# Hybrid layer on eight cores: the convolution's affine half is written back into its PSUM bank

## The chip, the cores and the metric

One Trainium2 chip; the program runs on 8 cores, one batch element of the input on each, with no traffic between them. The metric is device time in microseconds of the slowest core. The engines have these names: PE (TensorE), DVE (VectorE), ACT (ScalarE), POOL (GpSimd), SP (SyncE, which here issues all DMAs).

## The reference

A layer norm and residual around four parts in a row: a diagonal state-space layer, a ternary linear layer, a Mamba-like block, and the ternary linear layer again. The change lies in the Mamba-like block:

```python
xz = x @ W_in                                   # [.., 1024] x [1024, 4096]
x_branch, z_branch = jnp.split(xz, 2, axis=-1)  # 2048 channels each
xc = conv1d_depthwise_causal(x_branch, conv_w) + conv_b   # 4 taps
x_conv = jax.nn.silu(xc)
dt_low, Bm, Cm = split(x_conv @ W_x)            # 64, 16, 16
dt = sigmoid(dt_low @ W_dt + b_dt) * (DT_MAX - DT_MIN) + DT_MIN
def step(h, inp):                               # over the sequence, 16 states a channel
    h = exp(dt_t * A) * h + (dt_t * x_t) * B_t
    y_t = sum(h * C_t)
y = (ys + x_conv * D_param) * jax.nn.silu(z_branch)
return y @ W_out
```

The sequence has 4096 places on each core. The affine half of the title is half the biased convolution, xc/2: SiLU is computed as (tanh(xc/2) + 1) * (xc/2).

## The kernel before

The sequence is cut into 8 chunks `c` of 512 places. Channels lie on partitions: 2048 channels are 16 blocks `j` of 128, and two blocks are a pair `p` (8 pairs a chunk). The inner work is the state recurrence: for every chunk, pair and state `n` (16) one step, 8 x 8 x 16 = 1024 steps. A step is

- `u` on DVE (L963), the product of v = dt * x_conv (PSUM, 128x1024) and the broadcast row of B, written to PSUM;
- `s` on DVE (L975), two scans of 128x512, one for each block of the pair (jj = 0 and 1), into the ring in SBUF;
- `e` on ACT (L778), exp(dt * A) for the two scans of the next step;
- `z` on POOL (L828), the product of both states with the broadcast row of C, SBUF to SBUF; it waits for the second scan;
- `zs` on PE (L664), which adds `z` into ps_y through an identity matrix;
- `cc` on ACT (L783), which keeps the last column of the states for the next chunk.

Once a pair come `v` on DVE (L954, both inputs in SBUF, output in PSUM), `dm`, `dh`, `ds` (PE L644, ACT L763 and L767: the pair's dt), `zm`, `zt`, `g` (PE L650, ACT L789, DVE L980: the gate, of which `g` is a product of an SBUF and a PSUM operand), `dx` (PE L659) and two `yg` (DVE L990, which read ps_y).

All other work of the next and the previous chunk is laid between these steps. Each step has two slots, one behind each scan, 32 a pair and 256 a chunk; `heavy_table` says in which slots the convolution of chunk c + 1 is made while chunk c runs. For block j, with s = 142 + 4 j:

- slot s: `ix`, eight matmuls of the projection (PE L623), and `hl` (POOL)
- slot s + 1: `xb`, the cast of it to SBUF (ACT L738)
- slot s + 2: `ho` (POOL) and `cv`, four matmuls with diagonal matrices, the convolution (PE L632)
- slot s + 3: `ct`, the tanh, and `ci`, the affine half (ACT L744, L747)
- slot s + 5: `xc`, the SiLU product (DVE L946), which is kept for the recurrence of the next chunk.

Chunk 0 has no steps beside it: its 16 blocks are made one after the other in a lead-in. Chunk 7 prepares nothing, so there are 7 x 16 = 112 blocks inside steps.

Each engine runs its own instructions in the one global order that `order` yields, and waits on semaphores (`after`). Two PSUM banks, ps_a and ps_b (`BANK`), serve everything except v, u and y. `banks` hands them out along the global order: a stage that needs a bank takes the one that has been free for longer, and waits for the stage that frees it, named in `EMPTIED` (for `cv` that is `ci`, for `zm` it is `g`, for `dm` it is `dh`, for `ix` it is `xb`).

Of the kernel before, what the change touches and what calls it, by code (L numbers as in the profile page):

```python
# [7 lines left out]
F32 = mybir.dt.float32  # L8
BF16 = mybir.dt.bfloat16
AF = mybir.ActivationFunctionType  # L10
ALU = mybir.AluOpType
# [6 lines left out]
TC = 512  # L18
# [15 lines left out]
def put(tl, slot, *stages):  # L34
    tl.setdefault(slot, []).extend(stages)
# [67 lines left out]
def heavy_table(tl, c, t):  # L103

    for j in range(NJ):
        s = t + 4 * j
        put(tl, s - 5, ("wx", c, j), ("dg", c, j))
        put(tl, s, ("ix", c, j), ("hl", c, j))
        put(tl, s + 1, ("xb", c, j))
        put(tl, s + 2, ("ho", c, j), ("cv", c, j))  # L110
        put(tl, s + 3, ("ct", c, j), ("ci", c, j))
        put(tl, s + 5, ("xc", c, j))
    t = t + 4 * NJ + 2
    for j in range(NJ):
        put(tl, t + j // 2, ("xd", c, j))
    put(tl, t + 9, ("dl", c))
    put(tl, t + 11, ("bo", c))
# [50 lines left out]
def order(nch):  # L168
# [69 lines left out]
    "oa": lambda c, h, b: ("or", c, h, b), "fm": lambda c, w, b, h: ("fr", c, w, b, h),  # L238
    "tp": lambda c, w, b: ("te", c, w, b), "xp": lambda c: ("xs", c),
    "ya": lambda c, b, h: ("ra", c, b, h), "ix": lambda c, j: ("xb", c, j),  # L240
    "cv": lambda c, j: ("ci", c, j), "xd": lambda c, j: ("dl", c),
    "dm": lambda c, p, jj: ("dh", c, p, jj), "zm": lambda c, p, jj: ("g", c, p, jj),
}

# [50 lines left out]
def build_nc(L):  # L295
# [4 lines left out]
    bank, before = banks(seq)  # L300
# [28 lines left out]
    sb = lambda name, shape, dt: stack.enter_context(nc.sbuf_tensor(name, shape, dt))  # L329
# [13 lines left out]
    s_xln = [sb("s_xln%d" % i, [128, DM], BF16) for i in range(2)]  # L343
    s_junk = sb("s_junk", [128, DM], BF16)
    s_cth = [sb("s_cth%d" % i, [128, TC], F32) for i in range(2)]
    s_cli = [sb("s_cli%d" % i, [128, TC], F32) for i in range(2)]
    s_zg = [sb("s_zg%d" % i, [128, TC], F32) for i in range(2)]
    s_dg = [sb("s_dg%d" % i, [128, 4 * 128], BF16) for i in range(2)]
    s_dd = [sb("s_dd%d" % i, [128, 128], F32) for i in range(2)]
# [18 lines left out]
    s_cbh = sb("s_cbh", [128, NJ], F32)  # L368
# [4 lines left out]
    s_konst = sb("s_konst", [128, 5], F32)  # L373
# [5 lines left out]
    BANK = [psum("ps_a", TC), psum("ps_b", TC)]  # L379

    S = lambda name: stack.enter_context(nc.semaphore(name))
    sem = {k: S("t_" + k) for k in sorted({lane(st) for st in seq})}
# [4 lines left out]
    def after(*st):  # L387

        name, value = done[st]
        return sem[name], value  # L390
# [11 lines left out]
    XC = lambda c, j: tile(s_xc, (NJ * c + j) % NXC)  # L402
# [12 lines left out]
    with stack:  # L415
        with nc.Block() as block:
# [251 lines left out]
            def _(act):  # L668
# [4 lines left out]
                for st in seq:  # L673
                    k = st[0]
                    if k == "sm":
                        _, c, w, b = st
# [6 lines left out]
                    elif k == "sq":  # L683
                        _, c, w, b = st
# [9 lines left out]
                    elif k == "ln":  # L694
                        _, c, w = st
                        act.wait_ge(*after("l3", c, w))
                        act.activation(stat(w, 5), stat(w, 4), AF.Ln, bias=s_konst[:, 0:1]).then_inc(sem[k], 1)
                    elif k == "rs":
                        _, c, w = st
                        act.wait_ge(*after("ln", c, w))  # L700
                        act.activation(stat(w, 6), stat(w, 5), AF.Exp, scale=s_konst[:, 1:2]).then_inc(sem[k], 1)
                    elif k == "app":
                        _, c, w, b = st
# [6 lines left out]
                    elif k == "te":  # L710
                        _, c, w, b = st
# [13 lines left out]
                    elif k == "hab":  # L725
                        c = st[1]
# [5 lines left out]
                    elif k == "xb":  # L732
                        _, c, j = st
# [5 lines left out]
                    elif k == "ct":  # L739
                        _, c, j = st  # L740
                        act.wait_ge(*after("cv", c, j))
                        if c or j >= 2:
                            act.wait_ge(*after("xc", *((c, j - 2) if j >= 2 else (c - 1, NJ + j - 2))))
                        act.activation(s_cth[j % 2][:, :], BANK[bank["cv", c, j]][:, :], AF.Tanh, bias=s_cbh[:, j:j + 1], scale=s_konst[:, 2:3]).then_inc(sem[k], 1)  # L744
                    elif k == "ci":
                        _, c, j = st
                        act.activation(s_cli[j % 2][:, :], BANK[bank["cv", c, j]][:, :], AF.Identity, bias=s_cbh[:, j:j + 1], scale=s_konst[:, 2:3]).then_inc(sem[k], 1)  # L747
                    elif k == "dl":
                        c = st[1]
                        act.wait_ge(*after("xd", c, NJ - 1))  # L750
                        if c:
                            act.wait_ge(*after("dm", c - 1, NP - 1, 1))
                            act.wait_ge(*after("bo", c - 1))
                        ps = BANK[bank["xd", c, 0]]
                        act.copy(s_dlow[:, :], ps[0:DTR, :])
                        act.copy(s_bc[:, :], ps[DTR:96, :]).then_inc(sem[k], 1)
                    elif k == "dh":
                        _, c, p, jj = st
                        j = 2 * p + jj
                        act.wait_ge(*after("dm", c, p, jj))  # L760
                        if c or p >= 2:
                            act.wait_ge(*after("v", *((c, p - 2) if p >= 2 else (c - 1, NP + p - 2))))
                        act.activation(tile(s_dt[p % 2], jj), BANK[bank["dm", c, p, jj]][:, :], AF.Tanh, bias=s_bdth[:, j:j + 1], scale=s_konst[:, 2:3]).then_inc(sem[k], 1)  # L763
                    elif k == "ds":
                        _, c, p, jj = st
                        act.wait_ge(*after("dh", c, p, jj))
                        act.activation(tile(s_dt[p % 2], jj), tile(s_dt[p % 2], jj), AF.Identity, scale=s_konst[:, 3:4], bias=s_konst[:, 4:5]).then_inc(sem[k], 1)  # L767
                    elif k == "e":
                        _, c, p, n, jj = st
                        s = step_no(c, p, n)  # L770
                        a = NST * (2 * p + jj) + n
                        if s == 0:
                            act.wait_ge(*after("wc", 11))
                        if n == 0:
                            act.wait_ge(*after("ds", c, p, jj))
                        if s >= 2:
                            act.wait_ge(*after("s", *step(s - 2), jj))
                        act.activation(DA(s, jj), tile(s_dt[p % 2], jj), AF.Exp, scale=s_Aneg[:, a:a + 1]).then_inc(sem[k], 1)  # L778
                    elif k == "cc":
                        _, c, p, n = st  # L780
                        act.wait_ge(*after("s", c, p, n, 1))
                        a = 2 * (NST * p + n)
                        act.copy(s_Hcar[:, a:a + 2], H(step_no(c, p, n))[:, :, TC - 1]).then_inc(sem[k], 1)  # L783
                    elif k == "zt":
                        _, c, p, jj = st
                        act.wait_ge(*after("zm", c, p, jj))
                        if c or p:
                            act.wait_ge(*after("yg", *pair_before(c, p), jj))
                        act.activation(s_zg[jj][:, :], BANK[bank["zm", c, p, jj]][:, :], AF.Tanh, scale=s_konst[:, 2:3]).then_inc(sem[k], 1)  # L789
# [41 lines left out]
            def _(v):  # L831
# [19 lines left out]
                for j in range(KD):  # L851
                    d = v.tensor_single_scalar(s_xc[:, 2048 + 128 * j:2048 + 128 * (j + 1)], s_ident[:, :], s_Da[:, j:j + 1], ALU.mult)
# [14 lines left out]
                for st in seq:  # L867
# [66 lines left out]
                    elif k == "xc":  # L934
# [5 lines left out]
                        if NJ * c + j >= NXC:  # L940
# [2 lines left out]
                            v.wait_ge(*after("v", co, jo // 2))  # L943
                            v.wait_ge(*after("dx", co, jo // 2, jo % 2))
                            v.wait_ge(*after("xd", co, jo))
                        v.scalar_tensor_tensor(XC(c, j), s_cth[j % 2][:, :], 1.0, s_cli[j % 2][:, :], ALU.add, ALU.mult).then_inc(sem[k], 1)  # L946
                    elif k == "v":
                        _, c, p = st
                        v.wait_ge(*after("ds", c, p, 1))
# [77 lines left out]
```

## Time and profile before

| | us |
|---|---|
| median of 3 runs | 5078.68 |
| lowest, highest | 5071.66, 5191.59 |
| span of the profiled execution, slowest core (2) | 5076.5 |
| spans of the 8 cores | 5049.0 to 5076.5 |
| DVE busy | 4323.0 (85%) |
| PE busy | 3664.1 (72%) |
| POOL busy | 2559.8 (50%) |
| ACT busy | 2534.9 (50%) |

The span is from the first to the last instruction of the program and is 2.2 us under the median time. The profiled execution has no other time of its own. A busy share is a mean over the whole span; the first 300 us are lead-in, in which DVE does little.

### The profile page before, as it was taken

How to read it: one execution, taken by the hardware profiler on the slowest of the kernel's cores; microseconds unless marked ns; L12 is line 12 of the kernel's file. 1: busy time of each engine (PE TensorE's matmuls, PEld its weight loads, DVE VectorE, ACT ScalarE, POOL GpSimd, SP SyncE). 2: the span in 40 equal slices, each digit the busy share in tenths (PEclk: the TensorE clock that was granted, in tenths of full speed). 3: DMA queues.
4: the chain of work that ended last, by engine and by line, in shares of the span. 5: the costliest groups of instructions: out<-in, count | busy, mean ns of one | idle time of the engine just before them, and what ended most of it. 6: DMA issues, size and time to landing. Idle time of an engine off the chain costs nothing.

```text
span 5076.5 us, 60465 instructions; the slowest of 8 cores (5049.0 to 5076.5 us)
## 1 busy us (share of the span) xinstructions
PE 3664.1 (72%) x11266; PEld 1479.5 (29%) x11266; DVE 4323.0 (85%) x4213; ACT 2534.9 (50%) x4445; POOL 2559.8 (50%) x1297
## 2 busy tenths in 40 slices
PE   3266787867877787776878678777777768786667
PEld 1022332333323332332323233223323333232222
DVE  4069898899888998899988998989988999889995
ACT  3145653465535564456544655356644655443332
POOL 1235555455555455555554555554555555545552
PEclk8699898998988899999989999899999999899888
DMA  7755576667655465565646566565755647555453
GB/s 232 228 115 150 153 184 140 175 132 171 152 162 168 131 185 151 151 158 147 175 144 164 145 175 153 161 164 138 182 151 154 159 141 179 149 157 157 129 141 107
DMA packets 423006, 800.95 MB, mean 158 GB/s; under 512 B 47408, under 2 KB 85552, under 8 KB 415664
## 3 DMA queue, kind: packets, MB, share of 16 engines
q1 hardware_dynamic: 422640, 797.09, 59.0%
q14 instruction: 261, 2.14, 0.2%
q8 instruction: 105, 1.72, 0.1%
HBM read 745.01 MB, written 51.90 MB: 157 GB/s over the span
## 4 chain that ended last, share of the span: by engine, by line
DVE 39%; PE 25%; issue 22%; DMA 4%; POOL 4%; ACT 3%; DVEq 2%; SPq 1%; ACTq 0%; POOLq 0%
DVE s_ring L975 18%; DVE ps_u L963 16%; PE ps_y L664 9%; POOL s_ring L828 3%; PE ps_b L614 2%; PE ps_a L614 2%; DVE ps_v L954 2%; DMA s_ring<-Win 2%; PE ps_b L650 2%; PE ps_a L650 1%; PE ps_y L659 1%; PE ps_b L638 1%; DVE s_yg L990 1%; PE ps_b L605 1%; PE ps_a L605 1%
## 5 line engine op out<-in xcount | busy, mean ns | idle before, releaser
L828 POOL TENSOR_TENSOR s_ring<-s_ring 128x1024 f32<-128x1024 f32 x1024 | 2467.2, 2409 | 2218.5 <-DVE s_ring L975 2126.0
L664 PE MATMUL ps_y<-s_ring,s_ident 128*128 128x512 f32 x4096 | 2188.8, 662 | 929.6 <-POOL s_ring L828 927.5
L975 DVE TENSOR_TENSOR_SCAN s_ring<-s_ring,s_Hcar,ps_u 128x512 f32<-128x512 f32 x1792 | 2217.5, 1270 | 218.1 <-DVE ps_u L963 185.8
L778 ACT ACTIVATE s_ring<-s_dt,s_Aneg 128x512 f32<-128x512 f32 x2048 | 1449.3, 718 | 940.2 <-DVE s_ring L975 938.0
L664 PEld LDWEIGHTS ps_y<-s_ring,s_ident 128*128 128x128 f32 x4096 | 781.9, 205 | 2031.5 <-issue 2004.0
L963 DVE TENSOR_TENSOR ps_u<-ps_v,s_ring 128x1024 f32<-128x1024 f32 x1024 | 1260.1, 1231 | 86.3 <-DVE ps_v L954 10.9
L659 PE MATMUL ps_y<-s_xc,s_dd 128*128 128x512 f32 x256 | 198.9, 922 | 211.3 <-DVE s_yg L990 209.7
L975 DVE TENSOR_TENSOR_SCAN s_ring<-s_ring,ps_u 128x512 f32<-128x512 f32 x256 | 300.3, 1209 | 32.7 <-DVE ps_u L963 27.6
L783 ACT COPY s_Hcar<-s_ring 128x2 f32<-128x2 f32 x896 | 165.6, 185 | 154.0 <-DVE s_ring L975 153.4
L693 ACT ACTIVATE s_junk<-s_x 128x1024 bf16<-128x1024 f32 x128 | 134.6, 1052 | 195.2 <-DVE s_x L932 101.7
L623 PE MATMUL ps_b<-s_xm,s_winx 128*128 128x512 bf16 x624 | 150.9, 386 | 110.6 <-DMA s_winx<-win_t 101.2
L946 DVE SCALAR_TENSOR_TENSOR s_xc<-s_cth,s_cli 128x512 f32<-128x512 f32 x128 | 85.8, 670 | 159.7 <-ACT s_cli L747 159.7
L659 PEld LDWEIGHTS ps_y<-s_xc,s_dd 128*128 128x128 f32 x256 | 62.8, 271 | 323.5 <-issue 323.5
L789 ACT ACTIVATE s_zg<-ps_b,s_konst 128x512 f32<-128x512 f32 x62 | 42.6, 687 | 228.6 <-PE ps_b L650 228.6
L789 ACT ACTIVATE s_zg<-ps_a,s_konst 128x512 f32<-128x512 f32 x66 | 45.3, 687 | 217.4 <-PE ps_a L650 217.4
L605 PE MATMUL ps_b<-s_w,s_xw 128*128 128x512 bf16 x512 | 124.0, 386 | 13.3 <-DVE s_x L927 8.5
L605 PE MATMUL ps_a<-s_w,s_xw 128*128 128x512 bf16 x512 | 122.3, 382 | 13.0 <-DVE s_x L927 9.4
L650 PE MATMUL ps_a<-s_xm,s_winz 128*128 128x512 bf16 x528 | 127.7, 386 | 0.0
L806 POOL CAST s_yg<-s_ring 128x4096 bf16<-128x4096 f32 x12 | 43.2, 3600 | 165.1 <-DMA s_ring<-Win 140.6
L614 PE MATMUL ps_b<-s_w,s_yg 128*128 128x512 bf16 x512 | 122.0, 383 | 5.0 <-DMA s_w<-wlin_t 3.4
L738 ACT CAST s_xbs<-ps_b 128x512 bf16<-128x512 f32 x78 | 45.5, 583 | 155.4 <-PE ps_b L623 155.4
L954 DVE TENSOR_TENSOR ps_v<-s_dt,s_xc 128x1024 f32<-128x1024 f32 x64 | 107.9, 1686 | 16.7 <-ACT s_dt L767 16.7
(145 smaller groups left out, 2869.9 us busy)
## 6 DMA issues: line engine op xcount, KB each, us to landing
s_ring<-bcr SPq DMA_DIRECT2D x2048, 256.0 KB, 4.2
s_w<-wlin_t SPq DMA_DIRECT2D x48, 1024.0 KB, 7.4
s_winx<-win_t SPq DMA_DIRECT2D x128, 256.0 KB, 4.8
s_winz<-win_t SPq DMA_DIRECT2D x128, 256.0 KB, 5.2
s_x<-x SPq DMA_DIRECT2D x32, 512.0 KB, 7.8
s_ring<-Win SPq DMA_DIRECT2D x8, 2048.0 KB, 17.9
park<-s_x SPq DMA_DIRECT2D x32, 512.0 KB, 5.0
s_dg<-cdiag SPq DMA_DIRECT2D x128, 128.0 KB, 4.4
```

Source lines behind the costliest of these rows:

```text
L605: last = pe.matmul(ps[:, :], s_xw[:, TC * i + 128 * b:TC * i + 128 * (b + 1)], tile(s_w[h], i), start=(i == 0), stop=(i == KD - 1))
L614: last = pe.matmul(ps[:, :], s_yg[:, TC * (KD * e + i) + 128 * b:TC * (KD * e + i) + 128 * (b + 1)], tile(s_w[e], i), start=(e == 0 and i ...
L623: last = pe.matmul(ps[:, :], s_wx[j % 2][:, 128 * i:128 * (i + 1)], tile(s_xm[c % 2], i), start=(i == 0), stop=(i == KD - 1))
L650: last = pe.matmul(ps[:, :], s_wz[jj][:, 128 * i:128 * (i + 1)], tile(s_xm[c % 2], i), start=(i == 0), stop=(i == KD - 1))
L659: pe.matmul(tile(ps_y, jj), s_dd[jj][:, :], XC(c, 2 * p + jj), start=True, stop=False).then_inc(sem[k], 1)
L664: last = pe.matmul(tile(ps_y, jj), s_ident[:, :], Z(step_no(c, p, n))[:, jj, :], start=False, stop=(n == NST - 1))
L778: act.activation(DA(s, jj), tile(s_dt[p % 2], jj), AF.Exp, scale=s_Aneg[:, a:a + 1]).then_inc(sem[k], 1)
L783: act.copy(s_Hcar[:, a:a + 2], H(step_no(c, p, n))[:, :, TC - 1]).then_inc(sem[k], 1)
L828: pool.tensor_tensor(Z(s), H(s), both(CB(s)), ALU.mult).then_inc(sem[k], 1)
L954: v.tensor_mul(pair(ps_v, 0), pair(s_dt[p % 2], 0), pair(s_xc, i // 2)).then_inc(sem[k], 1)
L963: v.tensor_mul(pair(ps_u, 0), pair(ps_v, 0), both(BB(s))).then_inc(sem[k], 1)
L975: v.tensor_tensor_scan(H(s)[:, jj, :], DA(s, jj), tile(ps_u, jj), s_Hcar[:, a:a + 1] if c else 0.0, ALU.mult, ALU.add).then_inc(sem[k], 1)
```

## The change

`ci` writes its result over the PSUM bank from which it reads, instead of into the SBUF tile `s_cli`, which goes. Since `ct` reads the same bank, `ci` now waits for `ct`. `xc` reads the bank. The bank is therefore handed back by `xc` instead of `ci`, and `xc` moves one slot forward, from s + 5 to s + 4.

```diff
@@ heavy_table
         put(tl, s + 3, ("ct", c, j), ("ci", c, j))
-        put(tl, s + 5, ("xc", c, j))
+        put(tl, s + 4, ("xc", c, j))
@@ EMPTIED
-    "cv": lambda c, j: ("ci", c, j), "xd": lambda c, j: ("dl", c),
+    "cv": lambda c, j: ("xc", c, j), "xd": lambda c, j: ("dl", c),
@@ tiles
-    s_cli = [sb("s_cli%d" % i, [128, TC], F32) for i in range(2)]
@@ scalar, stage ci
-                        act.activation(s_cli[j % 2][:, :], BANK[bank["cv", c, j]][:, :], AF.Identity, bias=s_cbh[:, j:j + 1], scale=s_konst[:, 2:3]).then_inc(sem[k], 1)
+                        act.wait_ge(*after("ct", c, j))
+                        act.activation(BANK[bank["cv", c, j]][:, :], BANK[bank["cv", c, j]][:, :], AF.Identity, bias=s_cbh[:, j:j + 1], scale=s_konst[:, 2:3]).then_inc(sem[k], 1)
@@ vector, stage xc
-                        v.scalar_tensor_tensor(XC(c, j), s_cth[j % 2][:, :], 1.0, s_cli[j % 2][:, :], ALU.add, ALU.mult).then_inc(sem[k], 1)
+                        v.scalar_tensor_tensor(XC(c, j), s_cth[j % 2][:, :], 1.0, BANK[bank["cv", c, j]][:, :], ALU.add, ALU.mult).then_inc(sem[k], 1)
```

DVE, the last step of pair 5 in chunk 3, where block 11 of chunk 4 is made (L963 is `u`, L975 the scans, L946 `xc`, L954 `v` of the next pair). Before:

```order
L963 TENSOR_TENSOR ps_u<-ps_v,s_ring 128x1024 [waits t_bB3,t_s]
L975 SCALAR_TENSOR_TENSOR s_ring<-s_ring,s_Hcar,ps_u 128x512 [waits t_e,t_u,t_z,t_cc]
L975 SCALAR_TENSOR_TENSOR s_ring<-s_ring,s_Hcar,ps_u 128x512 [waits t_e]
L946 SCALAR_TENSOR_TENSOR s_xc<-s_cth,s_cli 128x512 [waits t_ct,t_ci,t_v,t_dx,t_xd]
L954 TENSOR_TENSOR ps_v<-s_dt,s_xc 128x1024 [waits t_ds,t_xc,t_u]
L963 TENSOR_TENSOR ps_u<-ps_v,s_ring 128x1024 [waits t_bB0,t_v,t_s]
```

The same place after the change:

```order
L963 TENSOR_TENSOR ps_u<-ps_v,s_ring 128x1024 [waits t_bB3,t_s]
L975 SCALAR_TENSOR_TENSOR s_ring<-s_ring,s_Hcar,ps_u 128x512 [waits t_e,t_u,t_z,t_cc]
L946 SCALAR_TENSOR_TENSOR s_xc<-s_cth,ps_b 128x512 [waits t_ct,t_ci,t_v,t_dx,t_xd]
L975 SCALAR_TENSOR_TENSOR s_ring<-s_ring,s_Hcar,ps_u 128x512 [waits t_e]
L954 TENSOR_TENSOR ps_v<-s_dt,s_xc 128x1024 [waits t_ds,t_xc,t_u]
L963 TENSOR_TENSOR ps_u<-ps_v,s_ring 128x1024 [waits t_bB0,t_v,t_s]
```

`xc` has moved from behind the second scan to ahead of it, and `v` now follows that scan.

PE, around the projection of block 8 of chunk 4, in chunk 3, pair 5, states 6 to 8 (L664 is `zs`, L644 `dm`, L623 `ix`, L632 `cv`; a wait for t_z is for POOL's `z`). Before:

```order
L632 MATMUL ps_b<-s_xbs1,s_dg1 128x512 [waits t_ci,t_dg1,t_hl,t_xb]
L632 MATMUL ps_b<-s_xbs1,s_dg1 128x512 x3
L664 MATMUL ps_y<-s_ring,s_ident 128x512 [waits t_z]
L644 MATMUL ps_a<-s_dlow,s_wdt 128x512 [waits t_xb,t_dl,ready]
L623 MATMUL ps_b<-s_xm0,s_winx0 128x512 [waits t_ci,t_wx0,t_te]
L623 MATMUL ps_b<-s_xm0,s_winx0 128x512 x7
...
L644 MATMUL ps_a<-s_dlow,s_wdt 128x512 [waits t_dh,t_dl,ready]
L632 MATMUL ps_b<-s_xbs0,s_dg0 128x512 [waits t_xb,t_dg0,t_hl]
```

The same place after the change, where the lines up to the removed tile's keep their numbers and those below stand one line higher:

```order
L631 MATMUL ps_b<-s_xbs1,s_dg1 128x512 [waits t_xc,t_dg1,t_hl,t_xb]
L631 MATMUL ps_b<-s_xbs1,s_dg1 128x512 x3
L663 MATMUL ps_y<-s_ring,s_ident 128x512 [waits t_z]
L643 MATMUL ps_a<-s_dlow,s_wdt 128x512 [waits t_xb,t_dl,ready]
L622 MATMUL ps_b<-s_xm0,s_winx0 128x512 [waits t_xc,t_wx0,t_te]
L622 MATMUL ps_b<-s_xm0,s_winx0 128x512 x7
...
L643 MATMUL ps_a<-s_dlow,s_wdt 128x512 [waits t_dh,t_dl,ready]
L631 MATMUL ps_b<-s_xbs0,s_dg0 128x512 [waits t_xb,t_dg0,t_hl]
```

The sequence is the same; the two waits for `ci` have become waits for `xc` of the block before.

## Rows read from the trace of the kernel before

**Rows 1.** The page: busy us and share of the span by engine, instructions.

```profile
PE 3664.1 (72%) x11266; PEld 1479.5 (29%) x11266; DVE 4323.0 (85%) x4213; ACT 2534.9 (50%) x4445; POOL 2559.8 (50%) x1297
```

**Rows 2.** Timeline of DVE, chunk 3, pair 5: start, duration (both us), line, operation.

```profile
2472.22 2.45 DVE L975 TENSOR_TENSOR_SCAN s_ring<-s_ring,s_Hcar,ps_u 128x512 f32<-128x512 f32 x2 [0.24 <-DVE ps_u L963]
2474.58 0.67 DVE L946 SCALAR_TENSOR_TENSOR s_xc<-s_cth,s_cli 128x512 f32<-128x512 f32 x1
2475.16 1.23 DVE L963 TENSOR_TENSOR ps_u<-ps_v,s_ring 128x1024 f32<-128x1024 f32 x1
2476.64 2.45 DVE L975 TENSOR_TENSOR_SCAN s_ring<-s_ring,s_Hcar,ps_u 128x512 f32<-128x512 f32 x2 [0.24 <-DVE ps_u L963]
2479.19 1.23 DVE L963 TENSOR_TENSOR ps_u<-ps_v,s_ring 128x1024 f32<-128x1024 f32 x1
2480.66 2.45 DVE L975 TENSOR_TENSOR_SCAN s_ring<-s_ring,s_Hcar,ps_u 128x512 f32<-128x512 f32 x2 [0.24 <-DVE ps_u L963]
```

**Rows 3.** Groups by line: count, busy us, mean ns, idle time before and its cause.

```profile
L946 DVE SCALAR_TENSOR_TENSOR s_xc<-s_cth,s_cli 128x512 f32<-128x512 f32 x128 | 85.8, 670 | 159.7 <-ACT s_cli L747 159.7
...
L980 DVE SCALAR_TENSOR_TENSOR s_zg<-s_zg,ps_a 128x512 f32<-128x512 f32 x66 | 44.4, 672 | 30.9 <-ACT s_zg L789 30.9
...
L954 DVE TENSOR_TENSOR ps_v<-s_dt,s_xc 128x1024 f32<-128x1024 f32 x64 | 107.9, 1686 | 16.7 <-ACT s_dt L767 16.7
```

**Rows 4.** Timeline of DVE, first and second scan of a step with `yg` between.

```profile
2518.77 1.28 DVE L975 TENSOR_TENSOR_SCAN s_ring<-s_ring,s_Hcar,ps_u 128x512 f32<-128x512 f32 x1 [0.24 <-DVE ps_u L963]
2519.97 1.26 DVE L990 SCALAR_TENSOR_TENSOR s_yg<-s_zg,ps_y 128x512 bf16<-128x512 f32 x2
2521.15 1.27 DVE L975 TENSOR_TENSOR_SCAN s_ring<-s_ring,s_Hcar,ps_u 128x512 f32<-128x512 f32 x1
```

**Rows 5.** The line of `v`: durations in ns, shortest, median and longest.

```profile
L954 DVE TENSOR_TENSOR ps_v<-s_dt,s_xc x64: 1205/1209/3385, 297.3 to 4936.7; 128x1024 f32<-128x1024 f32 x64
```

**Rows 6.** Timeline of DVE and POOL, end of chunk 3, pair 4.

```profile
2435.67 0.67 DVE L946 SCALAR_TENSOR_TENSOR s_xc<-s_cth,s_cli 128x512 f32<-128x512 f32 x1
...
2435.96 2.58 POOL L828 TENSOR_TENSOR s_ring<-s_ring 128x1024 f32<-128x1024 f32 x1 [1.54 <-ACT s_xbs L738]
...
2436.25 3.38 DVE L954 TENSOR_TENSOR ps_v<-s_dt,s_xc 128x1024 f32<-128x1024 f32 x1
...
2439.81 1.23 DVE L963 TENSOR_TENSOR ps_u<-ps_v,s_ring 128x1024 f32<-128x1024 f32 x1 [0.17 <-DVE ps_v L954]
```

**Rows 7.** Timeline of DVE at another `v`.

```profile
2655.11 2.45 DVE L975 TENSOR_TENSOR_SCAN s_ring<-s_ring,s_Hcar,ps_u 128x512 f32<-128x512 f32 x2 [0.24 <-DVE ps_u L963]
2657.48 1.21 DVE L954 TENSOR_TENSOR ps_v<-s_dt,s_xc 128x1024 f32<-128x1024 f32 x1
```

**Rows 8.** Timeline of ACT: `dh` and `ds`, then `ct` and `ci` of block 8.

```profile
2475.77 0.78 ACT L763 ACTIVATE s_dt<-ps_a,s_bdth,s_konst 128x512 f32<-128x512 f32 x1 [0.70 <-PE ps_a L644]
2476.64 0.81 ACT L767 ACTIVATE s_dt<-s_dt,s_konst 128x512 f32<-128x512 f32 x1
...
2478.07 0.76 ACT L744 ACTIVATE s_cth<-ps_b,s_cbh,s_konst 128x512 f32<-128x512 f32 x1
2478.73 0.76 ACT L747 ACTIVATE s_cli<-ps_b,s_cbh,s_konst 128x512 f32<-128x512 f32 x1
```

**Rows 9.** Timeline of DVE and ACT, block 0 of chunk 1.

```profile
620.17 2.33 DVE L975 TENSOR_TENSOR_SCAN s_ring<-s_ring,ps_u 128x512 f32<-128x512 f32 x2 [0.24 <-ACT s_ring L778]
620.73 0.76 ACT L747 ACTIVATE s_cli<-ps_a,s_cbh,s_konst 128x512 f32<-128x512 f32 x1
...
622.42 0.67 DVE L946 SCALAR_TENSOR_TENSOR s_xc<-s_cth,s_cli 128x512 f32<-128x512 f32 x1
```

**Rows 10.** Timeline of PE: projection of block 8 of chunk 4.

```profile
2471.37 1.90 PE L623 MATMUL ps_b<-s_xm,s_winx 128*128 128x512 bf16 x8
```

**Rows 11.** Timeline of DVE and PE in the lead-in.

```profile
242.96 0.69 DVE L946 SCALAR_TENSOR_TENSOR s_xc<-s_cth,s_cli 128x512 f32<-128x512 f32 x1 [2.99 <-ACT s_cli L747]
...
243.92 1.02 PE L632 MATMUL ps_a<-s_xbs,s_dg 128*128 128x512 bf16 x4 [0.94 <-ACT s_xbs L738]
```

## Prediction

> **What bounds the kernel now.** I first read the totals: the vector engine (DVE) is busy 4323 of 5076.5 us, 85%, more than any other engine [rows 1]. The empty part is mostly the lead-in; the first `v` stands at 297.3 us [rows 5]. From there on the vector engine runs one step after another: a product `u`, a scan for the first half of the pair, a scan for the second half. A step with nothing else in it takes 4.02 us from one `u` to the next (2475.16 to 2479.19) and its only idle time is the 0.24 us in which a scan waits for its own `u` [rows 2]. So a change counts where it adds to or takes from the vector engine's sequence inside the steps. The activation engine (ACT) and POOL are at 50%, PE at 72%: they matter only where the vector engine would have to wait for them.
>
> The edited work, `xc`, is one vector instruction of 670 ns, 128 times in all: 16 in the lead-in, which wait for ACT anyway, and 112 inside steps. All its waits add up to 159.7 us [rows 3], and the 16 of the lead-in make up the whole of it.
>
> **Term 1: the operand.** `xc` reads one PSUM operand in place of its second SBUF operand. The nearest row is `g` (L980): same operation and size, one operand in SBUF, one in PSUM, 672 ns against 670 ns [rows 3]. I take no cost. Bounds: the row's 2 ns x 128 = +0.3 us, and nothing below.
> Against the change speaks a rule of the Trainium skill (VectorE: DVE Perf Modes, section "The TRN2 errata — SBUF-src ops pay a fixed extra latency per instruction"): VectorE's fixed part is 120 cycles with a PSUM source and 58 from SBUF. By it `xc` would take 62 cycles more, 65 ns at 0.96 GHz, an estimate of 8.3 us over 128, and the sum below would be +4.8 in place of -3.5 us; the two rows do not show the difference.
>
> **Term 2: the place of xc in the step.** The table moves `xc` one half-step forward: from behind the second scan to between the two scans. Behind the second scan it stands where `u` would have to wait for that scan's end, and part of it is free: from the scan pair's start to the next `u` it is 2.94 us with `xc` (2472.22 to 2475.16) and 2.55 without (2476.64 to 2479.19), so it costs 0.39 us [rows 2]. Between the scans there is nothing to hide it. The row for that place is the two `yg` products between two scans: 2.38 us from scan to scan (2518.77 to 2521.15) where scan to next instruction alone is 1.20 (2518.77 to 2519.97), so 1.18 for two, 0.59 each [rows 4]. That is +0.20 us for each `xc`. It applies to 98 of the 112; the other 14 are term 3. 98 x 0.20 = **+19.6 us**. Bounds: 0 if the scans hide it after all, +22 if all 112 pay.
>
> **Term 3: the stall of v.** Once per pair the vector engine runs `v`, the only large product with both inputs in SBUF. All 64 take 107.9 us [rows 3], 1686 ns in the mean, but the shortest and the median are 1.21 us and the longest 3.38 [rows 5]: (107.9 - 64 x 1.21) / 2.17 = 14 slow ones. One of these is at 2436.25, right behind an `xc`; POOL's product `z`, which waits for the second scan, started at 2435.96, while `xc` still ran, and ended at 2438.54; `v` ended 1.09 us after that [rows 6]. A quick one is at 2657.48, directly behind a scan: it starts before POOL has heard of the scan's end [rows 7]. So with `xc` between them POOL wins the race and `v` waits out POOL's product. `xc` stands there in slot 31 of a pair, that is for j = 3 and 11: twice in each of the 7 chunks that have another one prepared beside them, 14 times. After the change the vector engine's order is scan, `xc`, scan, `v`, so `v` follows a scan directly as in the 50 quick ones. `v` to next `u` is 3.56 us in the slow case (2436.25 to 2439.81) and 1.21 + 0.17 = 1.38 in the quick one: 2.18 saved, less 0.02 since `xc` costs 0.59 there instead of 0.58 and rounding. 14 x 2.16 = **-30.2 us**. Bounds: -30.5, and 0 if POOL still comes first.
>
> **Term 4: ACT waits for itself.** `ci` overwrites what `ct` reads, so it waits for `ct`. Now `ci` starts 0.66 us after `ct` starts, overlapping it (2478.07, 2478.73); a pair of ACT instructions with such a wait (L763, then L767) starts 0.87 apart (2475.77, 2476.64) [rows 8]. So `ci` ends 0.2 us later. ACT is idle half the time and the scans' `e` inputs are ready a step ahead, so it costs something only where `xc` is tight. ACT's write into PSUM has no row; I take that it lasts as long as now, bounds 0.1 us either way, behind the same cover. `xc` asks for `ci` a half-step earlier: at chunk 1's first block `ci` ends at 621.49, while the second scan, whose place `xc` takes, starts about 620.17 + 1.12 = 621.29 (half of the way to the `xc` at 622.42) [rows 9]: it would wait 0.2 + 0.2 and some 0.1 for the signal, 0.5 us. Two or three more places are close to that. Sum **+1 us**, bounds 0 and +5.
>
> **Term 5: the bank is kept until xc is done.** This is the new wait. PE's conv or projection for the next block asked for `ci` before; now it asks for `xc` or takes the bank that `g` frees. For the conv of block j+1 that is harmless: it stands a whole step behind `xc` j in the order. At j = 8 it is not: both banks are in use (the other by `dm`), so projection 8 must wait for `xc` 7. That one started at 2471.37 [rows 10]. `xc` 7 will be at 2472.22 + 1.20 = 2473.42 [rows 2], ends 0.67 later, and PE starts some 0.2 after: 2474.3, **2.9 us late**. Behind it on PE stand the identity matmuls `zs`, `dm`, conv 8, and on ACT `dh`, `ds`, `e`, `ct`, `ci`; from projection 8 to the end of its `ci` (2478.73 + 0.76 [rows 8]) it is 8.12 us with no pause of length. `ci` 8 would end at 2474.3 + 8.12 + 0.2 = 2482.6, and `xc` 8 is due at 2480.66 + 1.20 + 0.20 = 2482.06. So the vector engine waits 0.6 to 0.7 us there. The gate matmuls and `g` behind it are late too and may add 0.1 to 0.3. I take 0.8 x 7 chunks = **+5.6 us**. Bounds: 0 (PE catches up) and 2.9 x 7 = +20.3 (nothing is absorbed).
>
> **Term 6: the lead-in.** The period is PE's and ACT's: conv, next projection, cast, conv; conv waits 0.94 us for the cast, and starts at 243.92, when `xc` ended at 242.96 + 0.69 = 243.65 [rows 11]. With `ci` 0.2 us later it is about a tie: **+0.5 us** for 15 blocks, bounds 0 and +3.
>
> **Sum:** -30.2 + 19.6 + 1 + 5.6 + 0.5 = -3.5 us. Against the profiled execution's span of 5076.5 that gives 5073.0; the median of the three runs is 5078.7, 2.2 above it, so the forecast is 5075 us: no change that a measurement can tell.
>
> **Rivals.**
> A, slower: PE's late start is not absorbed. The projection at j = 8 holds up `zs`, `dm`, `dh`, `ds` and through them `e` and `g`. It decides if the chain behind it leaves less than some 2 us of the 2.9 to be absorbed. Price +20.3 in place of 5.6: sum +11, 5090 us. For it: the chain has no pauses. Against it: `xc` 8 lies two steps off, and the scans' inputs are a step ahead.
> B, slower: `v` still finds POOL in front, so the change does not bring what the new order promises. Then term 3 is 0: sum +27, 5105 us. Against it: all quick `v` stand directly behind a scan or a tiny operation.
> C, faster: the new place of `xc` is as cheap as the old one and PE's delay is absorbed: -30.2 + 1.5 = -29, 5050 us. For it: `yg` is a pair, `xc` is alone. Against it: there is no idle time between two scans to hide it in.
> D, slower: `xc` waits for ACT in many steps, because ACT's PSUM write is slow. It needs more than 2 us more latency in most steps; 112 x 0.5 = +56, 5131 us.
>
> **How the numbers follow.** Forecast (5067 to 5085) 0.56, A 0.14, B 0.06, C 0.16, D 0.04, and 0.04 for what I do not see. The range 5048 to 5102 holds forecast, A and C. 2% is 101 us and about what a measurement of this kernel can tell from no change; only D with several times its price, or something unseen, gets there: faster 0.01, same 0.96, slower 0.03.
>
> **What the new profile would show.** `v` at 1.21 us for all 64; `xc` between two scans with 0.59 us to the next one; `ci` about 0.87 us after `ct`; projection waits of PE for `xc`, 7 of about 2.9 us, one a chunk; vector waits before `xc` of 0.5 to 1 us at j = 8. I would be wrong if the vector engine waits at most of the 112 `xc`, or if `v` keeps its 3.38 us.

## The result and the profile after

The changed kernel takes 1.0045 times as long as the kernel before, with a 95% interval of 1.0026 to 1.0063: slower by some 0.45%, 23 us. That is small, but the interval excludes no change, and it excludes the forecast of -3.5 us (a ratio of 0.9993). On the forecast's scale, with 5078.7 us before, it is about 5102 us where 5075 was forecast. The median of 13 runs is 5104.4 us (the lowest 5084.0), and 5161.0 (the lowest 5071.5) for 13 runs of the kernel before beside it. Runs in which a die's clock was held down lie in both medians and are left out of every ratio, so the medians can't be divided by each other, and means over traces below take only cores whose clock was not held down: all eight before and after, four to eight in the experiments.

The page of the changed kernel: its span, and busy time by engine, to lay beside [rows 1].

```profile
span 5088.2 us, 60418 instructions; the slowest of 8 cores (5067.4 to 5088.2 us)
PE 3659.9 (72%) x11091; PEld 1477.1 (29%) x11266; DVE 4304.8 (85%) x4213; ACT 2547.8 (50%) x4445; POOL 2531.9 (50%) x1297
```

The vector engine is busy 18 us less and the span is 12 us more. So idle time was added. The groups by line (columns as in [rows 3]) and the durations of `v` (as in [rows 5]) tell what went away.

```profile
L954 DVE TENSOR_TENSOR ps_v<-s_dt,s_xc 128x1024 f32<-128x1024 f32 x64 | 77.5, 1211 | 16.6 <-ACT s_dt L767 16.6
L946 DVE SCALAR_TENSOR_TENSOR s_xc<-s_cth,ps_a 128x512 f32<-128x512 f32 x78 | 52.3, 671 | 169.8 <-ACT ps_a L747 169.8
L946 DVE SCALAR_TENSOR_TENSOR s_xc<-s_cth,ps_b 128x512 f32<-128x512 f32 x50 | 33.3, 666 | 3.1 <-ACT ps_b L747 3.1
L954 DVE TENSOR_TENSOR ps_v<-s_dt,s_xc x64: 1205/1209/1233, 304.2 to 4946.9; 128x1024 f32<-128x1024 f32 x64
```

No `v` is slow any more: 107.9 us became 77.5, and the longest is 1.23 us where it was 3.38. The `xc` themselves take what they took (52.3 + 33.3 = 85.6 against 85.8), but their waits are 172.9 us where they were 159.7. The view of the line `xc` says who now waits for it.

```profile
who waited for it (us, times):
  PE ps_a L631: 11.8, 9
  PE ps_a L622: 11.5, 4
  PE ps_b L622: 8.5, 3
```

Projections (L622) wait 7 times, 2.86 us each: the seven of j = 8. Convs (L631) wait 9 times in the lead-in. Here is one of the seven from the vector engine's side: chunk 3, pair 5, the place of [rows 2], as the timeline of DVE has it (start, duration, line, operation, idle time before).

```profile
2480.89 1.28 DVE L975 TENSOR_TENSOR_SCAN s_ring<-s_ring,s_Hcar,ps_u 128x512 f32<-128x512 f32 x1 [0.24 <-DVE ps_u L963]
2482.09 0.66 DVE L946 SCALAR_TENSOR_TENSOR s_xc<-s_cth,ps_b 128x512 f32<-128x512 f32 x1
2482.66 1.27 DVE L975 TENSOR_TENSOR_SCAN s_ring<-s_ring,s_Hcar,ps_u 128x512 f32<-128x512 f32 x1
2484.04 1.23 DVE L963 TENSOR_TENSOR ps_u<-ps_v,s_ring 128x1024 f32<-128x1024 f32 x1
...
2491.39 0.69 DVE L946 SCALAR_TENSOR_TENSOR s_xc<-s_cth,ps_b 128x512 f32<-128x512 f32 x1 [0.56 <-ACT ps_b L747]
```

`xc` 7 stands between two scans and takes 0.57 us there (2482.09 to 2482.66); `xc` 8 waits 0.56 us. PE and ACT in the same stretch:

```profile
2483.11 1.89 PE L622 MATMUL ps_b<-s_xm,s_winx 128*128 128x512 bf16 x8 [2.84 <-DVE s_xc L946]
...
2489.48 0.76 ACT L743 ACTIVATE s_cth<-ps_b,s_cbh,s_konst 128x512 f32<-128x512 f32 x1
2490.33 0.75 ACT L747 ACTIVATE ps_b<-ps_b,s_cbh,s_konst 128x512 f32<-128x512 f32 x1
```

This is term 5 as forecast: PE stands idle for 2.84 us, and beside the scan pair the projection starts 3.07 us later than in [rows 2] and [rows 10] (2.9 forecast), 7.97 us from the projection to the end of `ci` (8.12 + 0.2), `ci` 0.85 us behind `ct` (0.87), the vector engine late by 0.56. But most of the 56 places (7 chunks, 8 cores) don't look so. Another, the timeline of core 2 in chunk 2, pair 5:

```profile
1882.85 0.66 DVE L946 SCALAR_TENSOR_TENSOR s_xc<-s_cth,ps_a 128x512 f32<-128x512 f32 x1
...
1883.87 2.98 PE L622 MATMUL ps_a<-s_xm,s_winx 128*128 128x512 bf16 x8 [2.84 <-DVE s_xc L946]
...
1891.22 0.18 ACT L783 COPY s_Hcar<-s_ring 128x2 f32<-128x2 f32 x1
...
1891.50 1.28 DVE L975 TENSOR_TENSOR_SCAN s_ring<-s_ring,s_Hcar,ps_u 128x512 f32<-128x512 f32 x1 [1.43 <-ACT s_Hcar L783]
...
1893.84 0.69 DVE L946 SCALAR_TENSOR_TENSOR s_xc<-s_cth,ps_a 128x512 f32<-128x512 f32 x1 [1.06 <-ACT ps_a L747]
```

The same eight matmuls take 2.98 us, not 1.89. Behind them a scan waits 1.43 us, 1.19 beyond its usual 0.24, for `cc` (L783), which stands behind the late `dh` and `ds` on ACT; then `xc` 8 waits 1.06: together 2.25 us in place of 0.56. The windows of core 2 (length; busy us and instructions of PE, PEld, DVE, ACT, POOL; granted clock; DMA share and GB/s) show the difference: first a place where the projection took 1.89 us, then this one and the 3 us behind it.

```profile
1285.70:1287.70 2.00, 1.89 (x9) 1.06 (x10) 1.90 (x2) 0.00 (x0) 0.85 (x1) 1.00 1.03 320
1883.80:1887.00 3.20, 3.13 (x9) 1.57 (x10) 2.85 (x3) 0.00 (x0) 2.09 (x1) 0.61 0.94 164
1887.00:1890.00 3.00, 3.00 (x8) 0.92 (x7) 2.90 (x3) 1.57 (x3) 1.13 (x3) 0.85 0.55 115
```

TensorE's granted clock is 1.00 in the first and 0.61 in the second: most of that stretch at the lower of its two levels, 1.2 GHz, the rest at 2.4. In the third it is 0.85, so the matmuls behind the projection are slowed too. With this it fits that the loss does not follow the projection's own time: it is 2.25 us in 29 of the 40 slow places, whether the projection took 2.6 us there or 3.5.

Last, the lead-in, the place of [rows 11]:

```profile
241.33 0.75 ACT L747 ACTIVATE ps_a<-ps_a,s_cbh,s_konst 128x512 f32<-128x512 f32 x1
...
242.19 0.69 DVE L946 SCALAR_TENSOR_TENSOR s_xc<-s_cth,ps_a 128x512 f32<-128x512 f32 x1 [3.46 <-ACT ps_a L747]
...
243.34 1.03 PE L631 MATMUL ps_a<-s_xbs,s_dg 128*128 128x512 bf16 x4 [1.30 <-DVE s_xc L946]
```

The conv now waits for `xc`, not for the cast, and starts 0.46 us after `xc` ends (242.88).

**Where the time is, by the traces.** Means over the cores counted; waits are the idle time beyond the usual 0.24 us before a scan.

| us | before | after | order alone |
|---|---|---|---|
| first to last `xc` of the lead-in | 55.0 | 61.6 | 54.9 |
| first `v` to the end | 4771.0 | 4779.0 | 4761.5 |
| waits of `xc` inside steps | 0 | 7.3 | 0.3 |
| all waits of scans beyond 0.24 | 11.7 | 18.8 | 11.7 |
| waits of `g` | 62.6 | 63.6 | 60.2 |
| span | 5062.7 | 5078.7 | 5050.0 |

"Order alone" is the first experiment. The new order brings 9.5 us; against it the changed kernel has +7.0 of waits for `xc`, +7.1 for scans and +3.4 for `g`, together 17.5, and 17.4 is what it takes longer from the first `v` on. Not all of it is shown to come from the bank: at j = 8 stand 12.5 us (6.6 before `xc` 8, 5.9 before the scan ahead), while the waits of `g` are 62.6 us in the kernel before and 61.9 in the experiment with the hold alone, so their +3.4 may be a difference between traces. With 6.6 us of the lead-in: -9.5 + 17.4 + 6.6 = +14.5 of the +16.0 between the spans; the remaining 1.5 is when the lead-in's first `xc` starts, which lies between 216 and 223 us in the traces of the kernels here.

### The profile page after: what moved, and what is told of

Same layout as the page of the kernel before. It is cut to its first block, busy times and chain, and to the rows that moved or that the text cites. A ratio compares the mean times of both kernels' runs of the same rounds, so it can differ in the third digit from the quotient of the medians.

```text
span 5088.2 us, 60418 instructions; the slowest of 8 cores (5067.4 to 5088.2 us)
## 1 busy us (share of the span) xinstructions
PE 3659.9 (72%) x11091; PEld 1477.1 (29%) x11266; DVE 4304.8 (85%) x4213; ACT 2547.8 (50%) x4445; POOL 2531.9 (50%) x1297
## 4 chain that ended last, share of the span: by engine, by line
DVE 41%; PE 23%; issue 22%; DMA 5%; POOL 4%; ACT 3%; DVEq 2%; SPq 0%; ACTq 0%; POOLq 0%
DVE s_ring L975 19%; DVE ps_u L963 16%; PE ps_y L663 8%; POOL s_ring L828 3%; PE ps_a L613 2%; PE ps_b L613 2%; DMA s_ring<-bcr 2%; DMA s_ring<-Win 2%; PE ps_a L649 2%; PE ps_b L649 1%; DVE s_yg L990 1%; DVE ps_v L954 1%; PE ps_b L604 1%; PE ps_a L604 1%; PE ps_b L637 1%
## 5 line engine op out<-in xcount | busy, mean ns | idle before, releaser
L975 DVE TENSOR_TENSOR_SCAN s_ring<-s_ring,s_Hcar,ps_u 128x512 f32<-128x512 f32 x1792 | 2225.9, 1270 | 226.0 <-DVE ps_u L963 184.0
L963 DVE TENSOR_TENSOR ps_u<-ps_v,s_ring 128x1024 f32<-128x1024 f32 x1024 | 1260.7, 1231 | 95.7 <-DVE ps_v L954 10.7
L975 DVE TENSOR_TENSOR_SCAN s_ring<-s_ring,ps_u 128x512 f32<-128x512 f32 x256 | 301.7, 1210 | 32.9 <-DVE ps_u L963 27.9
L658 PE MATMUL ps_y<-s_xc,s_dd 128*128 128x512 f32 x256 | 182.3, 852 | 167.8 <-DVE s_yg L990 166.2
L783 ACT COPY s_Hcar<-s_ring 128x2 f32<-128x2 f32 x896 | 165.5, 185 | 189.1 <-DVE s_ring L975 188.3
L622 PE MATMUL ps_b<-s_xm,s_winx 128*128 128x512 bf16 x588 | 148.5, 393 | 114.3 <-DMA s_winx<-win_t 99.4
L946 DVE SCALAR_TENSOR_TENSOR s_xc<-s_cth,ps_a 128x512 f32<-128x512 f32 x78 | 52.3, 671 | 169.8 <-ACT ps_a L747 169.8
L649 PE MATMUL ps_b<-s_xm,s_winz 128*128 128x512 bf16 x492 | 124.9, 396 | 1.4 <-issue 0.4
```

Of the source, the lines that this page charges most:

```text
L622: last = pe.matmul(ps[:, :], s_wx[j % 2][:, 128 * i:128 * (i + 1)], tile(s_xm[c % 2], i), start=(i == 0), stop=(i == KD - 1))
L649: last = pe.matmul(ps[:, :], s_wz[jj][:, 128 * i:128 * (i + 1)], tile(s_xm[c % 2], i), start=(i == 0), stop=(i == KD - 1))
L658: pe.matmul(tile(ps_y, jj), s_dd[jj][:, :], XC(c, 2 * p + jj), start=True, stop=False).then_inc(sem[k], 1)
L963: v.tensor_mul(pair(ps_u, 0), pair(ps_v, 0), both(BB(s))).then_inc(sem[k], 1)
L975: v.tensor_tensor_scan(H(s)[:, jj, :], DA(s, jj), tile(ps_u, jj), s_Hcar[:, a:a + 1] if c else 0.0, ALU.mult, ALU.add).then_inc(sem[k], 1)
```

## The experiments

The theory to test: the loss is the bank, held until `xc` is done. Its rival: ACT's write into PSUM, the wait of `ci` for `ct`, or the vector engine's read of PSUM.

**Order alone.** The kernel before with the new place of `xc`; SBUF tile, and `ci` frees the bank.

```diff
-        put(tl, s + 5, ("xc", c, j))
+        put(tl, s + 4, ("xc", c, j))
```

> The kernel before with xc one slot forward (s + 4) and nothing else: ci still writes the SBUF tile and frees the bank. Theory (the loss comes from the bank being held until xc is done): no xc waits at j = 8, scan waits at pair 5, state 9 gone, lead-in period 3.69 us, all v at 1.21 us; v saves 30 us, xc costs 0.2 us more in 98 steps, sum about -10 us, ratio to before 0.998. Rival 1 (writing and reading the PSUM bank is what costs): the same -10 us here. Rival 2 (the new place of xc costs more than 0.2 us a piece, through waits of its own): slower than before by 10 us or more, with the scans' and xc's waits of the changed kernel.

Ratio 0.9977 (0.9937 to 1.0017). All 64 `v` are quick, as the trace's row of them has it:

```profile
L954 DVE TENSOR_TENSOR ps_v<-s_dt,s_xc x64: 1205/1209/1232, 284.0 to 4902.5; 128x1024 f32<-128x1024 f32 x64
```

From the first `v` to that of chunk 7 it takes 11.0 us less than before; terms 2 and 3 sum to 10.6. By the traces the loss is in the rest of the change; the ratio's interval reaches past 1.

**The hold alone.** Order as above, tile kept, no wait of `ci` for `ct`, no write into PSUM; only the bank is kept until `xc`.

```diff
-    "cv": lambda c, j: ("ci", c, j), "xd": lambda c, j: ("dl", c),
+    "cv": lambda c, j: ("xc", c, j), "xd": lambda c, j: ("dl", c),
```

> xc one slot forward and the bank handed back by xc, but ci still writes the SBUF tile, xc reads that tile, and ci does not wait for ct: the hold of the bank without the PSUM write. Theory: as slow as the changed kernel except for the lead-in: projection 8 waits 2.7 us for xc 7, xc 8 waits about 0.9 us instead of 1.1, the scan of state 9 in pair 5 waits as in the changed kernel, lead-in period 3.9 us instead of 4.1; ratio to before 1.002 to 1.003. Rival 1 (PSUM access or the wait of ci for ct is the cost): like e1, 0.998.

Ratio 0.9995 (0.9954 to 1.0036), 4780.0 us from the first `v` to the end: the changed kernel's 4779.0. Waits of `xc` 6.4 and of the scan before it 7.3 (7.3 and 5.9 in the changed kernel). The seven late projections, in the view of `xc` of core 2 (who waited for it, us and times):

```profile
  PE ps_a L623: 11.6, 4
  PE ps_b L623: 8.5, 3
```

With nothing but the hold the whole loss behind the first `v` is there. The ratio came out under the 1.002 to 1.003 expected, and its interval holds the theory's value and the rival's 0.998 alike; it is the traces that tell them apart. The lead-in takes 58.5 us, +3.5 of the +6.6: a turn of it, from one `xc` to the next, is 3.69 us before, 3.88 here and 4.05 in the changed kernel. In the lead-in the rival therefore holds for about half: the rest comes with `ci` waiting for `ct` and writing PSUM.

**Block 7 through the tile.** The changed kernel, but for j = 7 and 15 `ci` writes the SBUF tile and frees the bank; 98 of 112 blocks in steps still go through PSUM.

```diff
-    "cv": lambda c, j: ("xc", c, j), "xd": lambda c, j: ("dl", c),
+    "cv": lambda c, j: ("ci" if j % 8 == 7 else "xc", c, j), "xd": lambda c, j: ("dl", c),
```

> The changed kernel, but for blocks 7 and 15 of each chunk ci writes an SBUF tile and frees the bank itself (and xc reads the tile); the other 14 blocks stay in PSUM. Projection 8 then waits for ci 7 as before. Theory: xc 8 waits (6.6 us a core) and the scan waits of pair 5, state 9 (7.1 us a core) go, the lead-in stays at 4.1 us a block; 13 to 15 us less than the changed kernel, ratio to before 1.000. Rival 1: only 2 of 16 blocks' cost goes, under 3 us, ratio 1.003 to 1.004.

Ratio 1.0017 (0.9971 to 1.0063), wide. Over the four cores counted, no late projection at j = 8, 0.9 us of waits for `xc`, and 4759.2 us from the first `v` on: 20 less than the changed kernel, where 13 to 15 was expected, and the same as order alone (4761.5). So ACT's write into PSUM, the wait for `ct` and the read of PSUM cost nothing inside the steps, and the rival falls there. The lead-in stays at 60.8, and the ratio's interval is too wide to tell 1.000 from 1.003.

**The same, with the lead-in through the tile too** (`"ci" if c == 0 or j % 8 == 7 else "xc"`).

> The changed kernel with the SBUF tile and the bank freed by ci for all blocks of chunk 0 and for blocks 7 and 15 elsewhere; 98 of the 112 blocks inside steps go through PSUM. Theory: both costs are gone, lead-in loop 55 us, no xc waits and scan waits at j = 8; what is left is the order's -10 us: ratio to before 0.998, the same as xc moved alone. Rival (PSUM access costs in itself): slower than that by 5 us or more between the first v and the end, with nothing in the waits to show for it.

Ratio 0.9971 (0.9955 to 0.9986): faster than before by a little. Lead-in 54.9, 4760.8 from the first `v` on. Its groups by line show all three forms of `xc`:

```profile
L949 DVE SCALAR_TENSOR_TENSOR s_xc<-s_cth,ps_a 128x512 f32<-128x512 f32 x54 | 35.9, 666 | 0.8 <-ACT ps_a L750 0.8
L949 DVE SCALAR_TENSOR_TENSOR s_xc<-s_cth,ps_b 128x512 f32<-128x512 f32 x44 | 29.2, 665 | 0.4 <-ACT ps_b L750 0.4
L949 DVE SCALAR_TENSOR_TENSOR s_xc<-s_cth,s_cli 128x512 f32<-128x512 f32 x30 | 20.4, 680 | 153.0 <-ACT s_cli L750 153.0
```

With the two terms repaired, PSUM in place of SBUF is worth nothing either way inside the steps (4760.8 us against 4761.5 in order alone; 0.9971 against 0.9977, whose intervals overlap).

**The bank's wait last.** The changed kernel, with `ps = bank_for(st)` behind the other waits of projection and conv. PE goes through the waits ahead of a matmul one by one; if the last to come true is the first listed, the rest are still to be gone through.

```diff
 # in ix and cv
-                        ps = bank_for(st)
...
+                        ps = bank_for(st)
```

> The changed kernel with PE's wait for the bank put behind its other waits, at ix and cv. In the changed kernel xc ends at 242.87 and the convolution starts at 243.34, with three more waits of PE between, 0.105 us each. Theory: three of these 0.105 us go from each turn of the lead-in (xc 0 to xc 15 takes 61.0 to 62.3 us now, 56.5 to 58 then) and 0.2 us from each late projection 8; sum -5 to -6 us against the changed kernel. Rival: the signal of the vector engine to PE itself takes 0.45 us; then nothing changes.

Ratio 1.0018 (0.9994 to 1.0042). Lead-in 58.0 over the six cores counted, in place of 61.6: 3.6 less, at the slow end of the 56.5 to 58 expected. A turn takes 3.79 us in place of 4.05. From its timeline of DVE and PE:

```profile
239.99 0.69 DVE L946 SCALAR_TENSOR_TENSOR s_xc<-s_cth,ps_a 128x512 f32<-128x512 f32 x1 [3.10 <-ACT ps_a L747]
...
240.88 1.03 PE L631 MATMUL ps_a<-s_xbs,s_dg 128*128 128x512 bf16 x4 [1.04 <-DVE s_xc L946]
```

From the end of `xc` (240.68) to the conv it is 0.20 us, not 0.46. Nothing was won at j = 8 (waits 7.5 + 5.7): PE started 0.2 us earlier, but fewer projections kept 1.9 us: 6 of 56, where it was 16.

**`cc` first.** The changed kernel, with `cc` ahead of `dh` and `ds` in the order of ACT, to free the scan that waits for it.

```diff
+            if jj == 0 and i and steps[i - 1][0] + 1 < nch:
+                yield ("cc",) + steps[i - 1]
...
-                if b[0] + 1 < nch:
-                    yield ("cc",) + b
```

> The changed kernel with the copy of the last state column (cc) ahead of dh and ds in the order of the half-step, so that on ACT it no longer stands behind the late dh and ds. Theory: the scan of state 9 in pair 5 waits for cc 7 because of these two; its wait (5.9 us a core, 1.4 where it occurs) goes or falls under 2 us; but what is gained before xc 8 comes back in xc 8's own wait, since that is paced by PE and ACT from xc 7 on: its 1.06 us become up to 2.4. Sum 0 to -3 us against the changed kernel. Rival: the scan waits for something else (z or e): no change of the 5.9 us.

Ratio 1.0034 (1.0007 to 1.0062). The scan no longer waits, and `xc` 8 waits for both:

```profile
1890.38 1.28 DVE L975 TENSOR_TENSOR_SCAN s_ring<-s_ring,s_Hcar,ps_u 128x512 f32<-128x512 f32 x1 [0.24 <-DVE ps_u L963]
1893.82 0.69 DVE L946 SCALAR_TENSOR_TENSOR s_xc<-s_cth,ps_a 128x512 f32<-128x512 f32 x1 [2.16 <-ACT ps_a L747]
```

2.16 us here, 13.8 in the mean of a core, against 6.6 + 5.9 = 12.5, and 4779.8 us from the first `v` on, as in the changed kernel. The delay is set by the chain `xc` 7, projection 8, conv 8, `ci` 8, and the scan's wait was only where part of it showed.

**PE kept busy.** The changed kernel with 11 matmuls of a tile of zeros, added into PSUM, ahead of projection 8: they fill the time in which PE waits for `xc` 7. They do work that the kernel has no use for and add zero.

```diff
+                        if c and j == 8:
+                            for i in range(11):
+                                pe.matmul(tile(ps_y, 0), s_zero[:, :], tile(s_xm[c % 2], 0), start=False, stop=False)
```

> The changed kernel with 11 extra matmuls of PE ahead of the late projection 8 of chunks 1 to 7 (bf16, 128x512, a zero matrix as weights, added to ps_y, so that they add nothing to the sum): they fill about 2.4 of the 2.8 us in which PE stands idle there. In the changed kernel the projection took 1.9 us in 16 of 56 places on the 8 cores and the vector engine then lost 0.64 us, but in 40 places it took 2.6 to 3.6 us with the granted clock partly at half, and the loss was 2.24 us. Theory (the idle stretch is what the clock falls after, and the low clock makes the larger part of the loss): most of the 56 projections take 1.9 us, the waits of xc 8 and of the scan of state 9 fall from 12.5 us a core to some 4.5 to 7, and the stretch from first v to end is 6 to 8 us shorter than in the changed kernel (4779). Rival (the low clock has to do with something else in that place): 12 us of waits as before, or more by the time of the matmuls.

Ratio 0.9984 (0.9934 to 1.0033). Core 2's timeline at the place of the 2.98 us above, and its window (columns as above):

```profile
1861.70 1.03 PE L621 MATMUL ps_y<-s_xm,s_zero 128*128 128x512 bf16 x4
...
1863.10 1.89 PE L626 MATMUL ps_a<-s_xm,s_winx 128*128 128x512 bf16 x8 [0.37 <-DVE s_xc L951]
...
1871.38 0.69 DVE L951 SCALAR_TENSOR_TENSOR s_xc<-s_cth,ps_a 128x512 f32<-128x512 f32 x1 [0.57 <-ACT ps_a L751]
```

```profile
1863.00:1865.00 2.00, 1.91 (x9) 1.08 (x10) 1.90 (x2) 0.00 (x0) 0.87 (x1) 1.00 0.83 198
```

The projection is as late as before (it waits for the same `xc` 7), but all 56 run at the full clock and take 1.9 us. The table sets the places of the kernels side by side; "full" are projections under 2.2 us, the loss is the wait of `xc` 8 and of the scan ahead of it.

| | idle of PE before, us | full: count, loss each | slow: count, loss each |
|---|---|---|---|
| before | 0 | 56, 0 | 0 |
| after | 2.7 to 3.2 | 16, 0.64 | 40, 2.25 |
| PE kept busy | 0.2 to 0.7 | 56, 0.65 | 0 |

The waits fall from 12.5 to 4.6 us and the time from the first `v` on from 4779.0 to 4767.2. That is 11.8 us, where 6 to 8 was expected; the waits at j = 8 account for 7.9 of it.

**Two blocks moved.** If the stall of `v` is what the order brings and the other 98 blocks only pay for it, move `xc` for j = 3 and 11 alone, with everything else as before.

```diff
-        put(tl, s + 5, ("xc", c, j))
+        put(tl, s + (4 if j % 8 == 3 else 5), ("xc", c, j))
```

> The kernel before with xc one slot forward for blocks 3 and 11 alone, the two a chunk behind which v stood; SBUF tile kept. Theory: the 14 stalls of v go (-2.16 us each) and nothing is paid in the other 98 steps: -30 us, ratio 0.994. If the stall of v is not the vector engine's loss to the end (something else ends the pair late), the ratio is 0.998 or more.

> The same kernel as e4 (xc one slot forward for blocks 3 and 11 alone), once more for a ratio. From e4's trace the stretch from the first v to the end is 4746 us against 4771 before and 4779 in the changed kernel: ratio 0.994 to 0.996.

> The same kernel as e4 and e8 (xc forward for blocks 3 and 11 alone), for a ratio with an interval: 0.994 to 0.996 by their traces.

The first two gave no ratio (lowest times 5049.7 and 5040.1 us), only traces; the third, the same kernel, gave 0.9940 (0.9908 to 0.9972). All three have no slow `v`, no wait of an `xc` inside steps, a lead-in of 55 to 56 us and 4746.2, 4743.6 and 4741.8 us from the first `v` on: 25 to 29 less than before. Against order alone it is 15 to 20 less, which is the price of the other 98 places (term 2: 19.6). The third's row of `v`, and an `xc` in its old place, hidden as in [rows 2]:

```profile
L954 DVE TENSOR_TENSOR ps_v<-s_dt,s_xc x64: 1206/1208/1233, 293.2 to 4900.2; 128x1024 f32<-128x1024 f32 x64
```

```profile
2435.49 2.45 DVE L975 TENSOR_TENSOR_SCAN s_ring<-s_ring,s_Hcar,ps_u 128x512 f32<-128x512 f32 x2 [0.24 <-DVE ps_u L963]
2437.86 0.67 DVE L946 SCALAR_TENSOR_TENSOR s_xc<-s_cth,s_cli 128x512 f32<-128x512 f32 x1
2438.44 1.22 DVE L963 TENSOR_TENSOR ps_u<-ps_v,s_ring 128x1024 f32<-128x1024 f32 x1
```

From scan pair to `u` it is 2.95 us again (2.94 in [rows 2]). This is the fastest kernel here: 0.6% faster than the kernel before.

## Why the forecast failed, term by term

**What bounds the kernel** was read rightly for the steps: every change inside them shows up in the vector engine's sequence, and the sum of its waits gives the times. But 6.6 of the +14.5 us lie outside, in the lead-in.

**Term 1, the operand:** right. Inside steps an `xc` with a PSUM operand has a median of 661 ns, with the SBUF tile 666 before and in order alone. The prediction weighed a rule of the Trainium skill (VectorE: DVE Perf Modes, section "The TRN2 errata — SBUF-src ops pay a fixed extra latency per instruction") by which the PSUM source would cost an estimated 65 ns more each; these two medians contradict it for this instruction, so the measurement decides.

**Term 2, the place of `xc`:** right. A step with an `xc` grew by 0.20 us in the median, 4.42 to 4.63.

**Term 3, the stall of `v`:** right. The step with `xc` and `v` went from 7.98 to 5.82 us, 14 times, -30.1 us; forecast -30.2. The Trainium skill (SBUF — State Buffer, section "SBUF: two separate sides") states that the vector engine with two inputs in SBUF and a GpSimd instruction that reads SBUF exclude each other for a whole instruction. The trace agrees: 14 stalls of 2.2 us before [rows 6], none once `v` comes first. Terms 2 and 3 together: -11.0 measured in order alone, -10.6 forecast.

**Term 4, ACT waits for itself:** right inside the steps. `ci` starts 0.85 us after `ct`, and the steps pay nothing beyond 0.3 to 0.9 us of waits a core. In the lead-in the same wait does cost; see term 6.

**Term 5, the bank held until `xc`:** this is the step that failed, by its size: 5.6 us forecast, 12.5 measured in the waits of `xc` 8 and of the scan ahead, 17.4 with all that the changed kernel takes longer than order alone. Place and mechanism were right, and so was the working for what it assumed: 0.64 us for each place whose projection took 1.9 us, where 0.6 to 0.7 was forecast. The unspoken assumption was that the projection still takes 1.90 us [rows 10] after PE has stood idle for 2.7 to 3.2 us. In 40 of 56 places it didn't; the granted clock was at 1.2 GHz for part of it and of the matmuls behind it, it took 2.6 to 3.6 us, and the loss was 2.25 us. Keeping PE busy shows that it is the idle stretch and not the lateness: with the same wait for `xc` 7 all 56 are at 1.9 us. The Trainium skill (TensorE: Matmul & The Clock Gate, section "HAM oscillation — how this bites in real kernels") says that PE's idle time between groups of matmuls can send it back to half its clock, so that the next group starts cold. The trace agrees in the 40; why the other 16 kept the full clock stays open. In those 40 places rival A came true, to which the prediction gave 0.14: of 2.84 us the chain of PE and ACT absorbs 0.6, where it absorbs 2.2 in the other 16.

**Term 6, the lead-in:** this step failed too, +0.5 us forecast and within 0 to 3, +6.6 measured (55.0 to 61.6, 0.44 a block). It was called a tie of cast and `xc`. By the prediction's own numbers it was not quite one: `xc` ends at 243.65, with `ci` 0.2 later at 243.85, and PE starts some 0.2 after, as term 5 has it, at 244.05, 0.13 behind the cast's 243.92. In a loop that is paid in every turn. In fact the loop became conv, `ct`, wait, `ci`, `xc`, conv. Its period went from 3.69 us to 4.05, in some turns 4.09 or 4.14; in four of the eight cores the second turn takes 4.7 to 5.2 us, behind a first one at a granted clock of 0.64 to 0.78. Taking back either change shows its share, and the shares overlap: without the wait of `ci` for `ct` and the PSUM write a turn takes 3.88, with the bank's wait listed last 3.79, which is 0.10 over the kernel before and near the 0.13 above. What was missed most is PE's side: the times of its waits before the conv of 243.34 are 242.91 for `xc`, then 243.02, 243.12 and 243.23 for three that had come true by then. Each costs 0.106 us in turn. Before, the late one stood last in the list.

**The sum.** Forecast: -30.2 + 19.6 + 1 + 5.6 + 0.5 = -3.5. By the traces it is -9.5 for the new order (terms 2 and 3, by order alone), +17.4 for the rest behind the first `v` (terms 1, 4 and 5, with 12.5 of it in the waits at j = 8) and +6.6 for the lead-in, +14.5 in all. The ratio says +23 with an interval from 13 to 32, which holds it.

## What to carry over

A buffer that is freed one stage later costs where the program has no other buffer: look up that place in the order (here one block in eight) and follow the late engine's chain, with its durations taken from rows where it had also stood idle before. What idle PE gains in slack it may lose in clock. And where a moved instruction repairs a few places, move it only in these: the two blocks of sixteen here bring 25 to 29 us, all blocks 10.

## What the runs showed of the hardware

- After PE had stood idle for 2.7 to 3.2 us, eight matmuls of 128x512 took 2.6 to 3.6 us in 40 of 56 places and 1.9 in 16. In the three other kernels with this late projection (hold alone, bank's wait last, `cc` first) 5, 6 and 3 of 56 took 1.9. With the idle time cut to 0.2 to 0.7 us it was 1.9 in 56 of 56. What decides between the few and the many stays open.
- PE goes through the waits ahead of a matmul at 0.106 us each, though they have come true. With the late one listed last, the conv starts 0.20 us after the end of `xc`, with it listed first 0.46, and a turn of the lead-in is 0.26 us shorter.
- ACT reading and writing the same PSUM bank, 128x512 in float32, takes 0.75 us, and 0.77 into SBUF (means over the 128 `ci` of a core, after and before).
